# The next batch's first stage moved into this batch's last stage, in a four-layer cross-attention kernel

## What was changed

In all batches but the last, the last memory layer and the MLP before it now also hold the next batch's prologue. The mask, the norm, its transposes and the first weights' split come in the MLP. The queries, keys, first values and maxima come in the memory layer, whose matmuls use other PSUM banks for it. Tiles in SBUF are laid out anew so that both fit, the loads of the next batch are issued earlier, and the last batch is a copy of the loop's body outside the loop. The context's high and low parts are made in two halves. The reciprocal square root of every norm is one GpSimd power on the 128x2 tile, between two semaphores. All probability tiles of a pair are added on GpSimd into one accumulator, so that two matmuls instead of four sum it. The output is stored by SyncE's queue instead of ScalarE's.

```diff
-ADD_DVE = (5, 7, 9, 11)
-ADD_POOL = tuple(kt for kt in range(KT) if kt not in ADD_DVE)
...
+                if more:
+                    sp.wait_ge(cd_mm.handle, cd_mm.at(b))
+                    sp.sem_inc(passed.handle, 1)
+                    load_early(b + 1)
+                    sp.wait_ge(gu_mm.handle, gu_mm.at(b * 6 + 5))
+                    sp.sem_inc(passed.handle, 1)
+                    load_pair(0)
+                    load_duo(0)
+                    load_ctx(b + 1)
+                    load_next(b + 1, 1)
+                    sp.wait_ge(pv1_mm.handle, pv1_mm.at(b * 2 + 1))
+                    sp.sem_inc(passed.handle, 1)
+                    load_rows(b + 1)
...
+            def prologue(b, first):
+
+                pool.wait_ge(var0_ready.handle, var0_ready.at(b))
+                pool.sem_inc(passed.handle, 1)
+                pool.tensor_tensor(rs[:, 2], rs[:, 0], rs[:, 1], ALU.pow).then_inc(rstd0_ready.handle, 1)
+                pool.wait_ge(rstd0_ready.handle, rstd0_ready.at(b))
                 pool.wait_ge(batch_ready.handle, batch_ready.at(b))
                 pool.sem_inc(passed.handle, 1)
...
+                if first:
+                    fill_keys(0)
+                    fill_keys(1)
+                else:
+                    fill_keys(1)
+                    pool.wait_ge(down_mm.handle, down_mm.at(b, 0))
                     pool.sem_inc(passed.handle, 1)
...
+                    fill_keys(0)
+                fill_queries(0)
+                fill_queries(1).then_inc(krows_ready.handle, 1)
                 queries(b * PAIRS, 0)
                 keys(b * PAIRS, 0, 0)
                 keys(b * PAIRS, 0, 1)
 
+            prologue(0, True)
...
+                def rsqrt(n):
+
+                    pool.wait_ge(var_ready.handle, var_ready.at(b, n))
+                    pool.sem_inc(passed.handle, 1)
+                    pool.tensor_tensor(rs[:, 2], rs[:, 0], rs[:, 1], ALU.pow).then_inc(rstd_ready.handle, 1)
+                    pool.wait_ge(rstd_ready.handle, rstd_ready.at(b, n))
+                    pool.sem_inc(passed.handle, 1)
+
                 def pair(p):
                     i = b * PAIRS + p
-                    for n, kt in enumerate(ADD_POOL[1:]):
+                    for n, kt in enumerate(range(1, KT)):
...
+                rsqrt(4)
+                rsqrt(5)
+                if more:
+                    prologue(b + 1, False)
+                rsqrt(6)
+
+            with pool.Fori(0, B - 1) as b:
+                body(b, True)
+            body(B - 1, False)
...
+                        if l == 1 and more and j == 3:
+                            queries((b + 1) * PAIRS, 0)
                     if l == 0:
                         cross_k(0)
                         cross_k(1)
+                    elif more:
+                        act.wait_ge(s1_mm.handle, s1_mm.at(i))
+                        context(b + 1)
+                        keys((b + 1) * PAIRS, 0, 0)
+                        keys((b + 1) * PAIRS, 0, 1)
+                        act.wait_ge(types_read.handle, types_read.at(b + 1))
+                        first_values(b + 1, 0)
+                        first_values(b + 1, 1)
                     act.wait_ge(mc_mm.handle, mc_mm.at(i, 1))
-                    act.activation(mct[:].rearrange("p c n -> p (c n)"), X[0][:, 0:512], ACT.Copy).then_inc(mct_ready.handle, 1)
+                    act.activation(mct[:].rearrange("p c n -> p (c n)"), (X[0][:, 0:512], PV[:])[l], ACT.Copy).then_inc(mct_ready.handle, 1)
                     if l == 0:
                         cross_k(2)
                         cross_k(3)
+                    elif more:
+                        for c in range(2, 5):
+                            first_values(b + 1, c)
                     act.wait_ge(gz_ready.handle, gz_ready.at(i))
                     act.activation(gth[:], gz[:], ACT.Tanh, scale=0.5).then_inc(gate_th.handle, 1)
+                    if l == 1 and more:
+                        for c in range(5, VT):
+                            first_values(b + 1, c)
...
                 def sums(i):
 
                     pe.wait_ge(pv_out.handle, pv_out.at(i))
                     pe.wait_ge(add_pool.handle, add_pool.at(i))
-                    pe.wait_ge(add_dve.handle, add_dve.at(i))
                     for h in range(2):
-                        for k in range(2):
-                            m = mm(PV[64 * h:64 * h + 64, NT:2 * NT], ones[:, 0:64], acc[:, k, h * NT:(h + 1) * NT], k == 0, k == 1)
+                        m = mm(PV[64 * h:64 * h + 64, NT:2 * NT], ones[:, 0:64], acc[:, 0, h * NT:(h + 1) * NT])
                     m.then_inc(sum_mm.handle, 1)
...
+                        if l == 1 and more and j == 3:
+                            prep_q((b + 1) * PAIRS, 0, b + 1)
                     pv(6)
                     pe.wait_ge(add1.handle, add1.at(i))
                     for k2 in range(2):
                         m = mm(PV[:, NT:2 * NT], ones, acc[:, 0, k2 * NT:(k2 + 1) * NT], k2 == 0, k2 == 1)
                     m.then_inc(sum1_mm.handle, 1)
+                    ahead = l == 1 and more
                     if l == 0:
                         cross_k(0)
                         cross_k(1)
+                    elif more:
+                        prep_k((b + 1) * PAIRS, 0, 0, b + 1)
+                        prep_k((b + 1) * PAIRS, 0, 1, b + 1)
+                        first_values(b + 1, 0)
+                        first_values(b + 1, 1)
+                        pe.wait_ge(q_hi.handle, q_hi.at((b + 1) * PAIRS))
+                        pe.wait_ge(q_lo.handle, q_lo.at((b + 1) * PAIRS))
+                    mc_t_bank, mc_bank, gate_bank = (X[0], X[1], MI) if l == 0 else (PV, MI, PV)
                     pe.wait_ge(pc_ready.handle, pc_ready.at(i))
                     for ch in range(DC):
-                        m = mm(X[0][:, ch * NT:(ch + 1) * NT], wmT[:, l, ch * P:(ch + 1) * P], pct[:])
+                        m = mm(mc_t_bank[:, ch * NT:(ch + 1) * NT], wmT[:, l, ch * P:(ch + 1) * P], pct[:])
                     m.then_inc(mc_mm.handle, 1)
                     for t in range(TT):
-                        m = mm(X[1][:, t * D:(t + 1) * D], pct[:, t * P:(t + 1) * P], wmT[:, l])
+                        m = mm(mc_bank[:, t * D:(t + 1) * D], pct[:, t * P:(t + 1) * P], wmT[:, l])
                     m.then_inc(mc_mm.handle, 1)
                     if l == 0:
                         cross_k(2)
                         cross_k(3)
+                    elif more:
+                        first_max(b + 1, 0)
+                        first_max(b + 1, 1)
+                        first_values(b + 1, 2)
+                        first_max(b + 1, 2)
                     for t in range(TT):
                         for n in range(4):
-                            if n == 2 and t == 0:
+                            if t == 0 and n == (0 if l else 2):
                                 pe.wait_ge(mct_ready.handle, mct_ready.at(i))
                             lhsT = hst[:, n, t * P:(t + 1) * P] if n < 2 else mct[:, n - 2, t * P:(t + 1) * P]
-                            m = mm(MI[:, t * D:(t + 1) * D], lhsT, wg[:, l, n], n == 0, n == 3)
+                            m = mm(gate_bank[:, t * D:(t + 1) * D], lhsT, wg[:, l, n], n == 0, n == 3)
+                        if ahead and t == 0:
+                            first_max(b + 1, 3)
+                            first_values(b + 1, 3)
+                            first_max(b + 1, 4)
                     m.then_inc(gate_mm.handle, 1)
+                    if ahead:
+                        for n in range(5, 8):
+                            first_max(b + 1, n)
+                            first_values(b + 1, n - 1)
+                        pe.wait_ge(gz_ready.handle, gz_ready.at(i))
+                        first_shifts(b + 1)
...
+                    if t == 0 and more:
+                        x0_transposed(b + 1)
...
                     if rms:
-                        link(tt(v, mv[:, :, 0], mv[:, :, 0], ALU.mult))
-                        link(dve.scalar_tensor_tensor(v, v, eps, mv[:, :, 1], ALU.add, ALU.add))
-                    else:
-                        link(ts(v, mv[:, :, 1], eps, None, ALU.add, ALU.bypass))
-                    dve.tensor_scalar(half, v, -0.5, None, ALU.mult)
-                    link(dve.tensor_scalar(w.bitcast(I32), v.bitcast(I32), 1, None, ALU.logical_shift_right))
-                    link(dve.tensor_scalar(y.bitcast(I32), w.bitcast(I32), -1.0, 1597463007.0, ALU.mult, ALU.add))
-                    for _ in range(3):
-                        link(tt(w, y, y, ALU.mult))
-                        link(tt(w, w, half, ALU.mult))
-                        link(dve.scalar_tensor_tensor(y, w, 1.5, y, ALU.add, ALU.mult))
...
+                        for t in range(TT):
+                            m = dve.tensor_scalar(mv[:, t, 1:2], mv[:, t, 0:1], mv[:, t, 0:1], mv[:, t, 1:2], ALU.mult, ALU.add)
+                        link(m)
```

(184 more changed lines are left out.)

461 lines of the change are left out of this document (226 added, 235 removed).

## What the kernel has to compute

```python
qn = layernorm(x, ln_q_g, ln_q_b)
q = qn @ Wq * scale
k, v = jnp.split(media @ Wkv, 2, axis=-1)
sim = jnp.einsum('bhid,bhjd->bhij', q, k)
attn = jax.nn.softmax(jnp.where(media_mask[:, None, None, :], sim, neg_inf), axis=-1)
out = jnp.einsum('bhij,bhjd->bhid', attn, v)
x = x + jnp.tanh(attn_gate) * (out.transpose(0, 2, 1, 3).reshape(B, N, INNER) @ Wo)
x = x + jnp.tanh(ff_gate) * (_gelu(layernorm(x, ln_ff_g, ln_ff_b) @ W1) @ W2)
# memory layers: attention of x over ctx (keys and values are projections of ctx),
# then _rmsnorm(x + sigmoid([x, mc] @ W_gate + b_gate) * mc)
```

## The kernel as it stood

| | before |
|---|---|
| median of three | 2481.84 us |
| the profiled execution | 2482.91 us, span 2481.1 us |
| busy: TensorE matmul | 2054.5 us, 83% |
| busy: TensorE weight load | 1495.6 us, 60% |
| busy: VectorE | 1440.0 us, 58% |
| busy: ScalarE | 923.9 us, 37% |
| busy: GpSimd | 577.1 us, 23% |
| chain of waits, by engine | PE 63%, DVE 21%, issue 10%, ACT 5% |

### Profiler output for the unedited kernel

How to read it: one execution, slowest core, us unless ns; L and a number is a source line. 1 busy time by engine, 2 the same in 40 slices (tenths; PEclk the granted TensorE clock), 3 DMA queues, 4 the chain that set the end, 5 groups by cost and what they waited for, 6 DMA issues and landing times.

```text
span 2481.1 us, 36903 instructions
## 1 busy us (share of the span) xinstructions
PE 2054.5 (83%) x12060; PEld 1495.6 (60%) x12060; DVE 1440.0 (58%) x2443; ACT 923.9 (37%) x1714; POOL 577.1 (23%) x520
## 2 busy tenths in 40 slices
PE   3999787988499978798849997879875998787986
PEld 2766575547366657555736666755564665674555
DVE  6777345753677634574377763467437776346733
ACT  1554122551255413255125441326413554131731
POOL 2555210000265511000035551100004555010000
PEclk9999898799699989889969998978996999897998
DMA  4000201001000010100110001010011000101000
GB/s 164 12 8 9 100 1 56 23 1 40 30 10 8 37 71 1 77 1 1 40 30 10 11 35 70 1 77 1 1 40 30 10 10 35 70 1 77 1 1 5
DMA packets 17634, 74.76 MB, mean 30 GB/s; under 512 B 2321, under 2 KB 9745, under 8 KB 13969
## 3 DMA queue, kind: packets, MB, share of 16 engines
q1 hardware_dynamic: 16272, 68.51, 7.5%
q10 hardware_dynamic: 1152, 3.67, 0.4%
HBM read 71.12 MB, written 1.05 MB: 29 GB/s over the span
## 4 chain that ended last, share of the span: by engine, by line
PE 63%; DVE 21%; issue 10%; ACT 5%; DMA 1%; DVEq 0%; SPq 0%; POOL 0%; ACTq 0%; POOLq 0%
PE x L744 25%; PE pv L744 17%; PE st L744 13%; PE mi L744 6%; DVE max_parts L1418 4%; DVE rstd_work L1301 1%; DVE prob_sums L1626 1%; ACT k_hi_lo L542 1%; DVE k_hi_lo L1301 1%; PE x L765 1%; DVE q_lo_shift L1427 1%; ACT probs L578 1%; DVE rstd_work L1362 1%; DVE max_cross L1651 1%; DVE bn_stats L1345 1%
## 5 line engine op out<-in xcount | busy, mean ns | idle before, releaser
L578 ACT ACTIVATE probs<-st 128x512 f32<-128x512 f32 x416 | 228.6, 596 | 346.7 <-PE st L744 344.9
L487 POOL TENSOR_TENSOR prob_sums<-prob_sums,probs 128x512 f32<-128x512 f32 x224 | 288.1, 1286 | 221.4 <-ACT probs L578 202.6
L1651 DVE TENSOR_REDUCE max_cross<-x 128x1 f32<-128x512 f32 x384 | 238.7, 682 | 73.5 <-PE x L744 71.3
L1418 DVE TENSOR_REDUCE max_parts<-x 128x1 f32<-128x832 f32 x256 | 248.7, 1014 | 15.1 <-PE x L744 13.4
L744 PE MATMUL st<-q_hi_hi,k_hi_lo 128*128 128x256 f32 x832 | 232.1, 310 | 14.8 <-DVE q_lo_shift L1427 14.8
L744 PE MATMUL pv<-probs,v 128*64 128x256 f32 x1664 | 230.9, 396 | 3.7 <-DVE recip_sum L1433 3.7
L744 PEld LDWEIGHTS st<-q_hi_hi,k_hi_lo 128*128 128x128 f32 x832 | 160.0, 192 | 93.5 <-issue 85.8
L744 PE MATMUL st<-q_lo_shift,k_hi_rows 128*128 128x256 f32 x832 | 210.9, 285 | 0.0
L444 POOL TENSOR_SCALAR k_hi_rows<-probs,const_cols 64x1664 fp32r<-64x1664 f32 x16 | 26.4, 1661 | 756.6 <-DVE probs L1370 756.3
L744 PE MATMUL x<-ck_stack,cq_blocks 128*128 128x512 f32 (+1 forms) x512 | 194.6, 446 | 2.6 <-DVE max_cross L1651 0.6
L744 PE MATMUL x<-k_hi_rows,q_hi 128*128 128x416 f32 x512 | 147.1, 385 | 28.6 <-DVE max_parts L1418 13.6
(11 more groups left out here) (278 smaller groups left out, 4333.7 us busy)
## 6 DMA issues: line engine op xcount, KB each, us to landing
w_gate_up<-in_wgu SPq DMA_DIRECT2D x4, 3072.0 KB, 10.1
w_ff<-in_w SPq DMA_DIRECT2D x8, 1024.0 KB, 6.7
w_qk<-in_wqk SPq DMA_DIRECT2D x4, 2048.0 KB, 8.9
w_pair<-in_w SPq DMA_DIRECT2D x32, 192.0 KB, 2.3
w_down<-in_wdn SPq DMA_DIRECT2D x4, 1536.0 KB, 13.4
w_dense<-in_wd SPq DMA_DIRECT2D x4, 1024.0 KB, 12.0
mask_ints<-in_mask SPq DMA_DIRECT2D x4, 832.0 KB, 4.4
ctx_t_raw<-in_ctxT SPq DMA_DIRECT2D x4, 832.0 KB, 6.3
```

What stands on the lines that cost most here:

```text
L487: pool.tensor_tensor(acc[:, 0], acc[:, 0], prob[:, kt % 4], ALU.add).then_inc(add_pool.handle, 1)
L578: act.activation(prob[:, kt % 4], ST[kt % 2][:], ACT.Exp, scale=HD0 ** -0.5).then_inc(p_exp.handle, 1)
L1418: dve.tensor_reduce(mxs[:, qt, h, half:half + 1], X[n % 2][:].rearrange("p (c n) -> p c n", c=2)[:, :, 0:QUART], AX.XY, ALU.max).then_inc( ...
L1651: t = dve.tensor_reduce(mxc[:, qt, h, c:c + 1], bank, AX.X, ALU.max)
```

## A guess before measuring

Bounds: a serial chain at batch boundaries, TensorE within pairs, VectorE's tiny operations at norms. Gains of 108 (boundaries), 34 (norms) and 10 us (pairs) sum to 152: 2482 less 152 is 2330 us, range 2285 to 2385.

## Measured

New time over old: 0.9417, so faster.

| | before | after |
|---|---|---|
| median | 2482.48 us (2481.72 to 2484.37, 4 runs) | 2338.09 us (2334.66 to 2341.61, 4 runs) |
| ratio, with its 95% interval | | 0.9417 (0.9401 to 0.9434) |
| the profiled execution's span | 2481.1 us | 2336.5 us |
| busy: TensorE matmul | 2054.5 us, 83% | 2001.2 us, 86% |
| busy: VectorE | 1440.0 us, 58% | 1299.6 us, 56% |

The change saves 144.4 us. The windows of the kernel after (columns as in the earlier trace rows) show where. The first runs from the MLP's last result to the shifts of the next batch's first pair, the second is that first pair, the third a pair in the middle, the fourth the first pair of the last batch, which runs in the copy outside the loop.

A forecast was written before the change was run, and what follows sets the result against it.

The forecast's parts named there:

- The boundary: Three batch boundaries: most of the 43 us serial chain fits in the memory layer; 36 us gained each, 108 us.
- its 7 us left over: At each boundary, 7 us of the 43 stay: the longer memory layer and the start of the loop.
- The norms: VectorE's 2.7 us string of tiny operations: with power and hand-overs about 1.3 us, 24 norms gain 1.4 us each, 34 us.
- The pairs: In each of 32 pairs 0.3 to 0.5 us gained, less what contention gives back: about 10 us.
- half of the sums' 1.09 us: Within a pair, half of the 1.09 us that the sums take goes.
- The relief of VectorE: Within a pair, VectorE, rid of its additions, answers some maxima earlier; no size of its own.
- GpSimd's load from a middle pair: In a pair, four more additions raise GpSimd from 14.94 to about 20 us, which still fits in 26.20.
- The strongest way to end slower: GpSimd can't keep the four probability buffers free: pairs take 30.5 instead of 26.2 us, losing 138 us; about 2512 us.

The follow-up runs named there:

- the move alone: The changed kernel with Newton's steps and the two accumulators put back, the store's queue and context halves staying: 2391.7 us, ratio 0.9633.

## Review

### Why the prediction was right, and which terms were mis-sized

The forecast was 2330 us (2285 to 2385), the kernel took 2338.09 us. The main cause of the 144.4 us is the overlap at the batch boundaries: with the move alone the kernel took 2391.7 us, 90.4 us less than before. The other two parts gave 39.8 us (the power alone, 2442.26 us) and 18.5 us (one accumulator alone, 2463.57 us). Each measured by itself, the three sum to 148.7 us. (The store's other queue and the context's halves are part of the move and were not measured by themselves.)

- **The boundary, forecast as 36 us gained three times, 108 us.** Right in mechanism. The stretch from the MLP's last result to the next pair's shifts fell from 83.5 to 46.4 us, 37 us each time and 110.7 in sum. The forecast kept the start of the loop within its 7 us left over. It lies outside them: behind the loop's jump TensorE stands still for 6.1 us after the shifts are ready, and the first pair grew from 26.5 to 32.3 us in two batches. With the loop written out the kernel took 2326.73 us, 11.4 us less. Net of the first pairs the boundaries gave 100 us. With the move alone the first pairs lost more, 19.9 instead of 10.5 us, as the last memory layer's Newton steps then ran beside GpSimd's additions and copies; so the other two parts also protect the overlap, which the forecast didn't count. Which of the two does it was not measured.
- **The norms, forecast as 24 times 1.4 us, 34 us.** The sum was near what the power gives by itself, 39.8 us, but the step took every norm to gain the same, and that step failed. Alone, 23 us came from the start and the boundaries, most of it from the norm of x, whose Newton steps had been stretched by GpSimd's fills beside them (one took 1.60 us instead of 0.17). In the changed kernel that norm has left the path of the boundary: with Newton's steps still in it, in the run of the move alone, the boundary took 45.2 us against 46.4. The rest of the kernel gained 18 us, and 12 of them are the cross-attention norm, 3.0 us a batch, where the shorter wait kept TensorE's clock at 1.00. Layer 0's MLP norm gave nothing, as its two normalising operations grew from together 0.73 to 3.54 us beside GpSimd's fill of v_cross. The first memory layer's norm and the self-attention norm behind it gave together 0.4 us over four batches, as TensorE waits for ScalarE's copies ahead of the transposes. The norm of the last MLP gave 1.0 to 1.5 us a batch.
- **The pairs, forecast as 10 us.** Undersized, with the right signs. One accumulator alone gave 18.5 us. With its two matmuls of the sums made twice, 15.3 us went back, 0.48 us a pair, near the 0.55 that half of the sums' 1.09 us says. The relief of VectorE is worth 17.4 us in the middle pairs of that run, of which 10.2 us go to the last pair of each batch. There GpSimd's additions run without a gap, and with one accumulator the pair takes 17.5 instead of 15.8 us. The forecast took GpSimd's load from a middle pair (about 20 of 26.2 us; it measured 19.84 of 24.5) and didn't look at the last one.
- **The strongest way to end slower, that GpSimd can't keep the probability buffers free,** didn't come true. In the last pair of a batch, where GpSimd's additions run without a gap, the exponentials waited 7.8 us for TensorE and never for GpSimd, as the profile has it (8.1 before); what came late was the finished sum, for which TensorE waited 2.9 instead of 0.8 us. In five middle pairs 4.3 us of the exponentials' waits ended with GpSimd's additions, and these pairs were shorter all the same. The forecast didn't have this path of a loss, by the sum and not by the buffers.

So 2330 us against 2338.09 us is partly luck, as errors offset each other: 8 us too much at the boundaries, 16 too much at the norms, and, the other way, some 12 too little in the pairs (22.3 against 10 in the profiled execution) and 4 not counted at the start. What stays open: with the power and the one accumulator in, a boundary is 1.2 to 1.3 us longer than with the move alone, and I didn't isolate why.

### What to carry to other kernels

A serial prologue between two loop turns is worth about its length less what its slowest engine adds to the stage that takes it in; here 37 of 43 us. Count the loop's jump as a term of its own. In the kernel before it cost VectorE 2.1 to 2.3 us at a boundary, while TensorE waited some 23 us there for the norm of x in any case. With that wait gone, TensorE's jump lies bare. Before work moves to another engine such as GpSimd, take its load from the stage in which the engine that sets the pace (here TensorE) has least to do, and look at which short operations will run beside its long ones.

### What the runs showed of the hardware that I had not expected

- A chain of tiny VectorE operations suffered much beside GpSimd's long fills of 1.66 us: operations on 128x2 took up to 1.60 us instead of 0.16 to 0.17, and the string from variance to x_normed 6.4 us. One 0.69 us power on GpSimd between two hand-overs took 1.2 us in the same place.
- A wait of TensorE shorter by 1.06 us (1.45 instead of 2.51) went with a stage shorter by 3.0 us: the granted clock stayed at 1.00 through the transposes instead of falling to 0.50, and eight matmuls behind the wait took 1.79 instead of 3.18 us.
- A hardware loop's jump held TensorE for 6.1 us after its inputs were ready. Five packets on the DMA queues of instructions stand in that stall; with the loop written out there is one, and no stall.
